# The attention's residual: added by TensorE in PSUM instead of by VectorE

**Profiler page.** One profiled execution on the slowest core, in us unless ns is written; L12 is line 12 of the kernel. 1 busy time (PEld: TensorE's weight loads), 2 busy tenths in 40 slices (PEclk: granted clock), 3 DMA queues, 4 the chain that ended last, 5 costly groups with the idle time before them and its releaser, 6 DMA issues.

```text
span 217.4 us, 3075 instructions; the slowest of 8 cores (209.1 to 217.4 us)
## 1 busy us (share of the span) xinstructions
PE 184.0 (85%) x1100; PEld 136.9 (63%) x1100; DVE 169.6 (78%) x241; ACT 130.7 (60%) x256; POOL 84.3 (39%) x54
## 2 busy tenths in 40 slices
PE   7599998999799969989598968986728998999970
PEld 7232433488698855878477856874417998766630
DVE  0079398966977987997979979999999876684654
ACT  2044893557866945895849948896578920853310
POOL 1000000059998747468455747767810020000002
PEclk9799969988859996999889999999985799999998
DMA  6998279942022360621620175006404100000002
GB/s 160 266 255 282 114 117 338 321 199 73 19 51 48 44 246 3 172 74 44 179 108 5 34 260 192 5 0 197 191 0 136 57 3 2 0 3 0 0 0 97
DMA packets 6270, 23.34 MB, mean 107 GB/s; under 512 B 848, under 2 KB 1232, under 8 KB 4464
## 3 DMA queue, kind: packets, MB, share of 16 engines
q1 hardware_dynamic: 5792, 21.98, 32.2%
q10 hardware_dynamic: 464, 1.18, 2.3%
HBM read 22.60 MB, written 0.56 MB: 107 GB/s over the span
## 4 chain that ended last, share of the span: by engine, by line
PE 56%; DVE 21%; issue 12%; ACT 6%; DMA 3%; POOLq 0%; DVEq 0%; POOL 0%
PE bank L1121 11%; DVE h L695 9%; PE bank L1100 7%; PE bank L1112 6%; DVE acc L706 5%; PE bank L928 4%; PE bank L924 4%; ACT probs L497 4%; DMA ctx_delta<-inT_dram 3%; DVE neg_max L713 3%; PE bank L1027 3%; PE bank L1056 3%; PE bank L1003 3%; PE bank L999 2%; PE bank L1065 2%
## 5 line engine op out<-in xcount | busy, mean ns | idle before, releaser
L373 POOL TENSOR_TENSOR b_x<-u,b_row 128x1024 f32<-128x1024 f32 x30 | 73.0, 2437 | 73.3 <-DVE u L669 44.8
L695 DVE TENSOR_TENSOR_SCAN h<-bank,b_x 128x512 f32<-128x512 f32 x64 | 75.2, 1208 | 3.2 <-ACT bank L489 3.2
L1121 PE MATMUL bank<-ones 128*128 128x128 f32 x326 | 53.3, 305 | 8.5 <-DVE acc L706 7.3
L489 ACT ACTIVATE bank<-ctx_delta,a_neg 128x512 f32<-128x512 f32 x64 | 44.5, 699 | 21.5 <-DVE h L695 21.0
L1121 PEld LDWEIGHTS bank<-ones 128*128 128x128 f32 x326 | 46.1, 212 | 15.5 <-DVE acc L706 9.6
L706 DVE SCALAR_TENSOR_TENSOR acc<-bank,c_cols,acc 128x512 f32<-128x512 f32 x32 | 23.5, 733 | 1.9 <-PE bank L1065 1.8
L1065 PE MATMUL bank<-ident,h 128*128 128x128 f32 x128 | 19.8, 304 | 2.8 <-DVE h L695 2.8
L1013 PE MATMUL bank<-ident,probs 128*128 128x128 f32 x64 | 10.8, 293 | 11.3 <-ACT probs L497 11.3
L497 ACT ACTIVATE probs<-bank,neg_max 128x128 f32<-128x128 f32 x64 | 18.5, 389 | 3.0 <-DVE neg_max L713 3.0
L1065 PEld LDWEIGHTS bank<-ident,h 128*128 128x128 f32 x128 | 16.8, 158 | 3.7 <-DVE h L695 3.5
L1027 PEld LDWEIGHTS bank<-v_aug,pT 128*128 128x128 f32 x128 | 16.4, 201 | 0.0
(11 more groups left out here) (122 smaller groups left out, 258.0 us busy)
## 6 DMA issues: line engine op xcount, KB each, us to landing
w_raw<-w_dram SPq DMA_DIRECT2D x6, 1024.0 KB, 7.1
b_row<-b_scratch SPq DMA_DIRECT2D x16, 256.0 KB, 4.2
d_a<-w_dram SPq DMA_DIRECT2D x4, 1024.0 KB, 12.4
xT_k<-xT_dram SPq DMA_DIRECT2D x1, 1024.0 KB, 12.3
x<-x_dram SPq DMA_DIRECT2D x1, 1024.0 KB, 18.3
xT_k<-w_dram SPq DMA_DIRECT2D x1, 1024.0 KB, 8.3
ctx_delta<-w_dram SPq DMA_DIRECT2D x1, 1024.0 KB, 4.9
wqkv<-wqkv_dram SPq DMA_DIRECT2D x1, 768.0 KB, 14.0
```

Source lines behind the costliest of these rows:

```text
L373: nc.gpsimd.tensor_tensor(b_x[:, n % 2, halves(i)], u[:, halves(i)], b_row[:, n % BROWS].unsqueeze(1).to_broadcast([P, EH, S]), ALU.mult)\
L489: nc.scalar.activation(bank_da[k % DA_BANKS][:], delta[:, c], ACT.Exp, scale=a_neg[:, c, n:n + 1])\
L695: nc.vector.tensor_tensor_scan(h[:, n % 2, c], bank_da[k % DA_BANKS][:], b_x[:, n % 2, c], 0.0, ALU.mult, ALU.add)\
L1121: mm(to[:, 0:P], ones[:], ones[:], start=True, stop=True)
```

**Starting point.**

- time, median of 2 runs: 221.93 us (220.38 to 223.48)
- profiled execution, its own time: 219.29 us
- span of its slowest core, the one profiled: 217.4 us
- PE busy: 184.0 us (85%)
- DVE busy: 169.6 us (78%)
- ACT busy: 130.7 us (60%)
- POOL busy: 84.3 us (39%)
- one scan (L695): 1208 ns, x64
- one gather (L706): 733 ns, x32
- one row maximum (L713): 670 ns, x16
- one softmax exponential (L497): 389 ns, x64, four for each unit
- chain that ended last: PE 56%, DVE 21%, issue 12%, ACT 6%

**Computes.**

```
attention:   c = x @ Wc + bc;  windows of 128 rows, 16 heads of 16
             probs = softmax(q k^T / 4 + rel_bias);  out = (probs v) @ Wd + bd
x1 = layernorm(x + out)
recurrence:  xi = in_proj ctx;  u = silu(causal_conv(xi) + conv_b)
             delta = softplus(dt_proj(x_proj(u)) + dt_b)
             state = state * exp(delta * A) + (delta * u) * B;  y = state . C  (16 states)
             s = (y + D u) * silu(x1)
x2 = layernorm(x1 + s)
ffn:         xq = quantise(norm(x2));  f = (silu(xq sign(Wg)^T) * (xq sign(Wu)^T)) sign(Wd)^T
out = layernorm(x2 + f)
```

**Change tried.** The output projection of a window gets one more matmul, the identity times `x1` (which holds x plus the bias), into the same PSUM bank. VectorE no longer adds; it takes the statistics from the bank, and ScalarE writes the normalised tile from the bank. The bank of the turn is held until ScalarE has written. The variance's epsilon and the negated mean times the root move to GpSimd; the buffer of the statistics becomes double. The second norm subtracts the mean and multiplies by the root in one VectorE operation, without the product on GpSimd. The window's context is normalised and transposed one slot later, the projection and the statistics stand two slots later, and the two transposes of a state stand two slots apart. One unit in four loses its warming matmuls.

The declarations of semaphores and of small tiles are left out of the diff.

```diff
--- before.py
+++ after.py
@@ -103,11 +103,11 @@
 
 
 def residual_slot(w):
+    return window_slot(w) + 7
+
+
+def out_slot(w):
     return window_slot(w) + 5
-
-
-def out_slot(w):
-    return window_slot(w) + 3
 
 
 def turn_uses():
@@ -115,8 +115,8 @@
     uses = []
     for s in range(SLOTS):
         n, at = divmod(s, EC)
-        if n and at == 0:
-            uses += [("state", OT * (n - 1) + i) for i in range(OT)]
+        if n and at % 2 == 0:
+            uses.append(("state", OT * (n - 1) + at // 2))
         uses += [("out", w) for w in range(TT) if out_slot(w) == s]
     return uses
 
@@ -169,11 +169,9 @@
         c_sb = c_pair[:, 0:HC].rearrange("p (h d) -> p h d", h=HEADS)
         cT = c_pair[:, HC:2 * HC].rearrange("p (c l) -> p c l", c=CC)
         bd_row = c_pair[:]
-        r1 = sb("r1", [P, 2, H])
         st1 = sb("st1", [P, 6])
-        mv1 = sb("mv1", [P, 2])
+        mv1 = sb("mv1", [P, 2, 2])
         ve1 = sb("ve1", [P, 1])
-        neg_mean1 = sb("neg_mean1", [P, 1])
         rs1 = sb("rs1", [P, 1])
         nm1 = sb("nm1", [P, 1])
 
...
@@ -375,16 +373,18 @@
                     .then_inc(bx_done, 1)
 
             def root1(w):
-                pool.wait_ge(ln1_step, 4 * w + 4)
+                pool.wait_ge(ln1_step, 2 * w + 2)
+                nc.gpsimd.tensor_scalar(ve1[:], mv1[:, w % 2, 1:2], LN_EPS, None, ALU.add).then_inc(rs1_done, 1)
+                if w:
+                    pool.wait_ge(x1_done, w)
+                pool.wait_ge(rs1_done, 2 * w + 1)
                 nc.gpsimd.tensor_tensor(rs1[:], ve1[:], neg_half[:, 0:1], ALU.pow).then_inc(rs1_done, 1)
-                pool.wait_ge(rs1_done, w + 1)
-                nc.gpsimd.tensor_tensor(nm1[:], neg_mean1[:], rs1[:], ALU.mult).then_inc(nm1_done, 1)
+                pool.wait_ge(rs1_done, 2 * w + 2)
+                nc.gpsimd.tensor_scalar(nm1[:], mv1[:, w % 2, 0:1], rs1[:], -1.0, ALU.mult, ALU.mult).then_inc(nm1_done, 1)
 
             def root2():
                 pool.wait_ge(gate_step, GATE_SUMS)
                 nc.gpsimd.tensor_tensor(small["rs2"][:], small["ve2"][:], neg_half[:], ALU.pow).then_inc(rs2_done, 1)
-                pool.wait_ge(rs2_done, 1)
-                nc.gpsimd.tensor_tensor(small["nm2"][:], small["neg_mean2"][:], small["rs2"][:], ALU.mult).then_inc(nm2_done, 1)
                 pool.wait_ge(gate_step, GATE_STEPS)
                 nc.gpsimd.tensor_tensor(small["rsq"][:], small["veq"][:], neg_half[:], ALU.pow).then_inc(rsq_done, 1)
 
@@ -516,7 +516,7 @@
 
                 n = H if w < OT else OWN
                 act.wait_ge(nm1_done, w + 1)
-                nc.scalar.activation(x1[:, w, 0:n], r1[:, w % 2, 0:n], ACT.Identity, bias=nm1[:], scale=rs1[:])\
+                nc.scalar.activation(x1[:, w, 0:n], out_bank(w)[:, 0:n], ACT.Identity, bias=nm1[:], scale=rs1[:])\
                     .then_inc(x1_done, 1)
 
             def sign(k, c):
@@ -596,7 +596,7 @@
                     if max_slot(a) + 1 == s:
                         probs_out(a)
                 for w in range(TT):
-                    if window_slot(w) + 2 == s:
+                    if window_slot(w) + 3 == s:
                         context_out(w)
                     if residual_slot(w) + 1 == s:
                         norm1(w)
@@ -726,23 +726,13 @@
                 nc.vector.tensor_tensor(c_sb, ctx_ps[:, :, 0:DH], p_rec[:].unsqueeze(2).to_broadcast([P, HEADS, DH]),
                                         ALU.mult).then_inc(c_done, 1)
 
-            def residual1(w):
+            def statistics1(w):
                 dve.wait_ge(out_mm, w + 1)
-                dve.wait_ge(xbd_done, w + 1)
+                nc.vector.bn_stats(st1[:], out_bank(w)[:]).then_inc(ln1_step, 1)
+                dve.wait_ge(ln1_step, 2 * w + 1)
                 if w >= 2:
-                    dve.wait_ge(x1_done, w - 1)
-                nc.vector.tensor_tensor(r1[:, w % 2], out_bank(w)[:], x1[:, w], ALU.add).then_inc(r1_done, 1)
-                dve.wait_ge(r1_done, w + 1)
-                nc.vector.bn_stats(st1[:], r1[:, w % 2]).then_inc(ln1_step, 1)
-                dve.wait_ge(ln1_step, 4 * w + 1)
-                nc.vector.bn_aggr(mv1[:], st1[:]).then_inc(ln1_step, 1)
-                dve.wait_ge(ln1_step, 4 * w + 2)
-                if w:
-                    dve.wait_ge(nm1_done, w)
-                nc.vector.tensor_scalar(ve1[:], mv1[:, 1:2], LN_EPS, None, ALU.add).then_inc(ln1_step, 1)
-                if w:
-                    dve.wait_ge(x1_done, w)
-                nc.vector.tensor_scalar(neg_mean1[:], mv1[:, 0:1], -1.0, None, ALU.mult).then_inc(ln1_step, 1)
+                    dve.wait_ge(nm1_done, w - 1)
+                nc.vector.bn_aggr(mv1[:, w % 2], st1[:]).then_inc(ln1_step, 1)
 
             def gate():
 
@@ -762,12 +752,11 @@
                     nc.vector.bn_aggr(mv2[:, i], st2[:, i]).then_inc(gate_step, 1)
                 dve.wait_ge(gate_step, 4 * OT)
                 nc.vector.tensor_scalar(small["ve2"][:], mv2[:, :, 1], LN_EPS, None, ALU.add).then_inc(gate_step, 1)
-                nc.vector.tensor_scalar(small["neg_mean2"][:], mv2[:, :, 0], -1.0, None, ALU.mult).then_inc(gate_step, 1)
 
             def norm2(i):
-                dve.wait_ge(nm2_done, 1)
+                dve.wait_ge(rs2_done, 1)
                 dve.wait_ge(state_Td, OT * DS)
-                nc.vector.tensor_scalar(x2[:, i], acc[:, i], small["rs2"][:, i:i + 1], small["nm2"][:, i:i + 1], ALU.mult, ALU.add)\
+                nc.vector.tensor_scalar(x2[:, i], acc[:, i], mv2[:, i, 0:1], small["rs2"][:, i:i + 1], ALU.subtract, ALU.mult)\
                     .then_inc(x2_done, 1)
 
             def quantise():
@@ -892,10 +881,10 @@
                 if n and at % 2:
                     gather(n - 1, at // 2)
                 for w in range(TT):
-                    if window_slot(w) + 1 == s:
+                    if window_slot(w) + 2 == s:
                         context(w)
                     if residual_slot(w) == s:
-                        residual1(w)
+                        statistics1(w)
             gate()
             for i in range(OT):
                 norm2(i)
@@ -1006,7 +995,7 @@
                             last.then_inc(score_mm, 1)
 
             def probs_T(a):
-                if a % GROUPS:
+                if a % GROUPS > 1:
                     stay_warm(spare, WARM_PROBS)
                 pe.wait_ge(exp_done, a + 1)
                 for j in range(HG):
@@ -1044,7 +1033,7 @@
                 elif TURNS[k - 2][0] == "state":
                     pe.wait_ge(gath_done, TURNS[k - 2][1] + 1)
                 else:
-                    pe.wait_ge(r1_done, TURNS[k - 2][1] + 1)
+                    pe.wait_ge(x1_done, TURNS[k - 2][1] + 1)
 
             def attention_out(w):
                 turn_free(("out", w))
@@ -1053,8 +1042,9 @@
                 if w == 0:
                     pe.wait_ge(wd_ld, 16)
                 for c in range(CC):
-                    last = mm(out_bank(w)[:], cT[:, c], wd[:, c], start=c == 0, stop=c == CC - 1)
-                last.then_inc(out_mm, 1)
+                    mm(out_bank(w)[:], cT[:, c], wd[:, c], start=c == 0, stop=False)
+                pe.wait_ge(xbd_done, w + 1)
+                mm(out_bank(w)[:], ident[:], x1[:, w], start=False, stop=True).then_inc(out_mm, 1)
 
             def state_T(n, i):
                 turn_free(("state", OT * n + i))
@@ -1160,9 +1150,8 @@
             stay_warm(bank_turn[0], WARM_FIRST)
             for s in range(SLOTS):
                 n, at = divmod(s, EC)
-                if n and at == 0:
-                    for i in range(OT):
-                        state_T(n - 1, i)
+                if n and at % 2 == 0:
+                    state_T(n - 1, at // 2)
                 for a in range(UNITS):
                     if a % 2 == 0 and max(max_slot(a) - SCORES_AHEAD, 0) == s:
                         scores(a)
@@ -1198,7 +1187,7 @@
 POOL_CONSTS = 3
 PREP_BIAS = 1
 PREPS = 2
-GATE_SUMS = 4 * OT + 2
+GATE_SUMS = 4 * OT + 1
 GATE_STEPS = GATE_SUMS + 3
 QUANT_MULS = OT + 2
 QUANT_STEPS = QUANT_MULS + 2 * OT
```

More of the change, by code:

```diff
@@ L212, in decoder_layer @@
         mv2 = sb("mv2", [P, OT, 2])
-        small = {k: sb(k, [P, OT]) for k in ("ve2", "neg_mean2", "rs2", "nm2", "veq", "rsq", "am", "q_rec", "q_mul",
+        small = {k: sb(k, [P, OT]) for k in ("ve2", "rs2", "veq", "rsq", "am", "q_rec", "q_mul",
                                             "q_inv", "q_out", "ve3", "rs3")}
@@ L271, in decoder_layer @@
         conv_step = [sem(f"conv_step{c}") for c in range(EC)]
-        max_done, rec_done, c_done, r1_done, ln1_step, gate_step, quant_step = (
-            sem(n) for n in ("max_done", "rec_done", "c_done", "r1_done", "ln1_step", "gate_step", "quant_step"))
+        max_done, rec_done, c_done, ln1_step, gate_step, quant_step = (
+            sem(n) for n in ("max_done", "rec_done", "c_done", "ln1_step", "gate_step", "quant_step"))
         half_done = sem("half_done")
@@ L277, in decoder_layer @@
```

(4 more changed lines are left out.)

**Forecast.** The prediction took VectorE to bound the kernel where the change acts. Its terms, -2.7 - 3.0 + 2.8 = -2.9 us, led from 221.9 to 219.0 us, range 215.0 to 222.5.

**Outcome.** Slower: a run takes 3.2% more time than it did.

The changed kernel takes 228.85 us (median of 11 runs, 227.1 to 236.15) against 222.66 us for the kernel before (10 runs, 219.22 to 223.95). The ratio is 1.032 (95% interval 1.022 to 1.042): slower by about 3%.

A forecast was written before the change was run, and what follows sets the result against it.

The forecast's parts named there:

- VectorE loses four adds, 2.7 us: Four residual adds of 0.68 us leave VectorE, nearly all on its queue: 2.7 us saved, tiny column operations not counted.
- 3.0 us of VectorE's waits in the windows come back: In the attention windows, later context normalisation and spread state transposes return 3.0 of 6.5 us waiting for values and projection.
- TensorE's fifth matmul and the dropped warming net to nothing: In each window a fifth full-width matmul adds 0.47 us on TensorE; some warming matmuls fall away; net zero.
- The held bank: In four windows a later state's transpose waits for ScalarE's write: 0.7 us lost in each, 2.8 us in all.
- At the tail nothing comes of the removed product: At the tail VectorE stops waiting for one GpSimd product, but TensorE's warming ends later, at 181.07; no gain.
- The strongest way to the other side: Held bank stalls TensorE, clock falls, windows lose 2.0 us each, no waits return: 227.2 us; slower by over 2%: 0.10.

**Why the prediction was wrong.**

The prediction was 219.0 us, a little faster; the measured ratio is 1.032, slower. **The main cause is the warming matmuls that the change drops ahead of the transposes of one attention unit in four, in slots where the output projection comes soon after and the state's transposes right behind it.** (The change writes the projection two slots later; VectorE's gather adds the transposed states up.) Without them TensorE idles 1.5 to 2.2 us in one stretch, its granted clock then falls to 0.50 (in 20 of 24 cases), the projection takes 3.48 us in place of the 1.88 us of full clock, and the gather waits up to 5.3 us for the transposes behind it. The low clock by itself is no news: in the first window of the kernel before, the projection took 3.54 us, but VectorE's add waited only 1.51 us for it. With those warming matmuls alone put back, into another bank of PSUM for which TensorE first waits, the kernel took 0.999 (0.992 to 1.006) of the time before, and 22 of 24 waits behind the projection were 2.02 us; in the changed kernel 20 of 24 were 3.7 or 5.3 us. On average over its cores these waits are 11.9 us, 5.8 us more than at full clock. In a repeat of the changed kernel, one core whose gather waited 7.3 us more than its neighbour's, 5.0 us of it behind the projection, ran 7.4 us longer.

Point by point:

- *VectorE loses four adds, 2.7 us.* Right: its busy time fell from 169.6 to 166.5 us, the small column operations included.
- *3.0 us of VectorE's waits in the windows come back.* The named waits did go: those for the values fell from 3.6 to 1.1 us, those for the projection to nothing. But the wait for the projection only changed its name. The statistics no longer wait; the gather in front of them does, since the new slots put projection, added residual and transposes in one row on TensorE. Even at full clock that is 2.02 us in each of three windows, 6.1 us.
- *TensorE's fifth matmul and the dropped warming net to nothing.* This is the step that failed. It booked warming matmuls by their duration, as work saved, and not by what they keep up. The sum had no term for the clock on the path; putting back some 0.7 us of work in a window took the 3% away.
- *The held bank (kept until ScalarE has written the normalised tile) costs 0.7 us in each of four windows.* The mechanism was right, the size was 1.2 to 1.4 us, 5.2 us in all. Yet it did not decide the result: with a copy in place of the hold, which costs VectorE about what the add did, the kernel took 1.035 (1.017 to 1.053) of the time before, no better than the change.
- *At the tail nothing comes of the removed product.* Nothing in the runs speaks against it; VectorE's wait for GpSimd ahead of the second norm is 0.8 us where it was 1.1 us.
- *The strongest way to the other side* named stalls in TensorE's order and a falling clock, at 227.2 us. That was near in size, but by luck: it was tied to the held bank, while the gap that matters is before the projection, where no hold acts. The clock does fall behind the held bank too (0.50 from 126 us, after TensorE idled 2.08 us for ScalarE's write), but it does so as well in the kernel with the warming back, which shows no loss.

Why is it no gain even with the warming back? From core 5 of each trace: gather waits are 11.6 us (about 6.1 us behind the projection, 5.0 us behind the held bank, 0.6 us elsewhere), with 1.3 us at the maxima and 1.1 us at the values, 14.0 us in all. The kernel before had 3.6 + 3.6 = 7.2 us in that stretch. That is 6.8 us more of waiting. Against it stand 3.0 us less of work, 0.3 us less waiting at the second norm and, by the pages of the slowest cores, 2.6 us less idle time before the scans (3.2 to 0.6 us). The span was 211.6 us against 209.8 us, on different chips; the ratio, 0.999, says that the two are even. What the change takes off VectorE it gives back as waits.

The Trainium skill, "TensorE: Matmul & The Clock Gate", Part 1 ("The HAM clock gate"), says that a gate passes only part of the 2.4 GHz clock's pulses, half of them when the array has been idle, and all of them when it has been busy. The trace agrees in this: 0.50 behind the idle stretch of 2.15 us, 1.00 where warming fills it. It differs where the clock stood at 0.50 from 112.0 to past 118.0 us with TensorE busy all the time; there the measurement decides.

What stays open: why, within one program and the same window, the clock stays up on one core and falls for about 3.4 or 6.8 us on another (that is what makes a wait of 2.0, 3.7 or 5.3 us); and what the add on TensorE costs in the old slots, where it took 1.011 (0.989 to 1.034) with the warming dropped, and in a single comparable run with the warming back about 3% more than before.

**What to carry to other kernels.**

A warming matmul is not work of its own duration: before dropping one, look at what idle stretch it splits, at the granted clock of the stretch behind it, and at who waits for the work there, and price that work at half the clock. When a block of matmuls is moved in an engine's fixed order, ask what comes right behind it and who waits for that; here a wait left one instruction's name and came back, larger, under another's. If the cores of one execution differ in span, set their waits and clocks side by side before comparing kernels: here two cores that ran one program already pointed to the cause, which the experiment then showed.

**What the runs showed of the hardware.**

Cores that run the same program in the same execution get different clocks in the same window: the waits behind the projection came in steps of 2.0, 3.7 and 5.3 us (mostly 1.2, 2.8 and 4.3 us with VectorE's add in the same slots), not in a spread, and each step of 1.65 us went with about 3.4 us more at 0.50. In the changed kernel it fell behind the idle stretch ahead of the projection in 20 of 24 cases (six of eight cores with 1.5 us idle, 14 of 16 cases with 2.15 us); on cores 0 and 3 it stayed at 1.00 in the second window with the same 2.15 us. And on core 2 it came back late: from 112.0 to past 118.0 us, with TensorE busy all of that time, it stood at 0.50.
